# Layer 3's weights, masks and turned input made inside layer 1's norm and layer 2's tiles

## What was changed

The eight raw weights, the norm's scale and offset and the biases of layer 3 are loaded in layer 1's norm stage, behind layer 2's own loads, and the bias products are made there. Layer 2's slots split the weights (high parts on ScalarE in slots 0 to 4, low parts on VectorE in slots 1 to 8), fold the value bias, and make the masks on GpSimd (slots 10 to 12). As each tile of x is finished, the following slots take its moments, normalise, turn and split it, so h_hi and h_lo are made tile by tile; the pipeline has six slots after the last tile in place of three, and layer 3's preparation stage is left out. Within layer 2 the context's norm moves from VectorE to GpSimd, a copy of the context on GpSimd goes, the negation of the maxima is done by the reduction itself, and maxima, exponentials, reciprocals and weights are signalled for each of a tile's two sequences apart. The hardware loop becomes straight code. The diff, cut to its core:

```diff
+def last_weights(chip, tag, phases, score_scale, tensors, small, raws):
...
+    splits = [(i, k) for i in PHS for k in "kqvo"]
+    HI_SLOT = (0, 0, 0, 1, 1, 2, 3, 4)
+    LO_SLOT = (1, 2, 3, 4, 5, 6, 7, 8)
+    MASK_COUNT = (32, 16)
+    def norm_sync(sp):
+        for i, ph in enumerate(phases):
+            for k in "qkvo":
+                sp.dma_start(raw[i][k][:], ph[k][0].rearrange("(c p) n -> p c n", p=P)).then_inc(raw_in[i], 16)
+            for a in range(2):
+                sp.dma_start(gain[i][:, a, :], columns(ph["norm"][a]), allow_slow_non_contiguous=True).then_inc(gain_in[i], 16)
+        for i, ph in enumerate(phases):
+            for n, k in enumerate("qkv"):
+                sp.dma_start(cols[i][:, 2 * n:2 * n + 2], columns(ph[k][1]), allow_slow_non_contiguous=True).then_inc(cols_in, 16)
+    def norm_tensor(pe, offset_ps):
+        for i, ph in enumerate(phases):
+            pe.wait_ge(raw_in[i], 64)
+            pe.wait_ge(gain_in[i], 32)
+            for n, k in enumerate(ph["normed"]):
+                for x in range(QB):
+                    for c in range(CH):
+                        last = pe.matmul(offset_ps[:, i, 2 * n + x:2 * n + x + 1], raw[i][k][:, c, x * P:(x + 1) * P],
+                                         gain[i][:, 1, c:c + 1], start=c == 0, stop=c == CH - 1)
+            last.then_inc(offsets_made, 1)
+    def norm_vector(dve, offset_ps):
+        dve.wait_ge(cols_in, 96)
+        for i, ph in enumerate(phases):
+            n = QB * len(ph["normed"])
+            dve.wait_ge(offsets_made, len(phases))
...
+    def scalar(act, s):
+        if s == 0:
+            act.wait_ge(bias_done, 3)
+            for i, ph in enumerate(phases):
+                for c in range(CH):
+                    last = act.activation(bv_wide[:, i, c, :], chip.ident[:], ACT.Identity, bias=ph["bias_cols"][:, BV + c:BV + c + 1], scale=0.0)
+                last.then_inc(wide_done, 1)
+        for (i, k), slot in zip(splits, HI_SLOT):
+            if slot == s:
+                w = phases[i]["w"][k][0]
+                act.wait_ge(raw_in[i], 64)
+                if k in phases[i]["normed"]:
+                    act.wait_ge(gain_in[i], 32)
+                    for c in range(CH):
+                        last = act.activation(w[:, c, :], raw[i][k][:, c, :], ACT.Copy, scale=gain[i][:, 0, c:c + 1])
+                else:
+                    last = act.activation(w[:], raw[i][k][:], ACT.Copy)
+                last.then_inc(w_hi_done, 1)
+    def tensor(pe, s, half_ps):
+        if 1 <= s <= len(phases):
+            i = s - 1
+            pe.wait_ge(wide_done, i + 1)
+            if i > 0:
+                pe.wait_ge(bo_done, i)
+            for c in range(CH):
+                last = pe.matmul(half_ps, bv_wide[:, i, c, :], raw[i]["o"][:, c, :], start=c == 0, stop=c == CH - 1)
+            last.then_inc(bv_made, 1)
+    def vector(dve, s, half_ps):
+        if 2 <= s <= len(phases) + 1:
+            i = s - 2
+            dve.wait_ge(bo_in, 32)
+            dve.wait_ge(bv_made, i + 1)
+            dve.tensor_tensor(phases[i]["bo_row"][:], half_ps, phases[i]["bo_row"][:], ALU.add).then_inc(bo_done, 1)
+    def vector_low(dve, s):
+        for n, ((i, k), slot) in enumerate(zip(splits, LO_SLOT)):
+            if slot == s:
+                hi, lo = phases[i]["w"][k]
+                dve.wait_ge(w_hi_done, n + 1)
+                if k in phases[i]["normed"]:
+                    for c in range(CH):
+                        last = dve.scalar_tensor_tensor(lo[:, c, :], raw[i][k][:, c, :], gain[i][:, 0, c:c + 1], hi[:, c, :].bitcast(F32),
+                                                        ALU.mult, ALU.subtract)
+                else:
+                    last = dve.tensor_tensor(lo[:], raw[i][k][:], hi[:].bitcast(F32), ALU.subtract)
+                last.then_inc(w_lo_done, 1)
+    def gpsimd(pool, s):
+        if s == 10:
+            ready_masks(chip, pool, tag, 16, 16, head_pick, side_mask, tensors["head_mask"], tensors["vb"])
+        if s in (11, 12):
+            ph = phases[s - 11]
+            pool.wait_ge(mask_in, sum(MASK_COUNT))
+            pool.tensor_scalar(ph["mask_bias"][:], ph["masks"][:], -1.0, 10000.0, ALU.add, ALU.mult).then_inc(biases_made, 1)
+            pool.wait_ge(biases_made, s - 10)
+            pool.tensor_scalar(ph["masks"][:], ph["masks"][:], score_scale, None, ALU.mult).then_inc(masks_done, 1)
...
                 gather_moments(chip, dve, regathered)
+                beside["vector"](dve, offset_ps)
...
-                         lambda hooks: turn_input(chip, "l3ah", beside=hooks, bare=True), beside, place)
+        tensors = narrow_tensors(chip, "l3a", 16, 16, phases, True, keep, place)
+        with ExitStack() as raws:
+            layer2(chip, last_weights(chip, "l3p", phases, scale, tensors, beside["head_sync"], raws))
+        narrow_attention(chip, "l3a", 16, 16, phases, scale, True, None, beside, place, tensors)
...
+        def tiles(slot):
+            for n in range(NT + 6):
+                slot(n, n, n < NT, 1 <= n <= NT, 2 <= n <= NT + 1, 3 <= n <= NT + 2)
...
+                    t = done_tile(n, 2)
+                    if t is not None:
+                        if t > 0:
+                            pe.wait_ge(h_lo_done, t)
+                        if conv:
+                            pe.wait_ge(value_done, n)
+                        pe.wait_ge(ln_rows_done, t + 1)
+                        for c in range(CH):
+                            turn = pe.transpose(value_ps[:, D + c * P:D + (c + 1) * P], ln_rows[t % 2][:, c * P:(c + 1) * P], chip.ident[:])
+                        turn.then_inc(ln_turned, 1)
...
+                def spread_of_tile(t):
+                    own = slice(t, t + 1)
+                    pool.wait_ge(ln_gathered, t + 1)
+                    pool.tensor_scalar(ln_spread[:, own], chip.x_moments[:, own, 1], 1e-5, None, ALU.add).then_inc(ln_spread_done, 1)
+                    pool.wait_ge(ln_spread_done, 2 * t + 1)
+                    pool.tensor_tensor(ln_inverse[:, own], ln_spread[:, own], chip.minus_half[:], ALU.pow).then_inc(ln_inverse_done, 1)
+                    pool.wait_ge(ln_inverse_done, t + 1)
+                    pool.tensor_tensor(ln_spread[:, own], chip.x_moments[:, own, 0], ln_inverse[:, own], ALU.mult).then_inc(ln_spread_done, 1)
+                    pool.wait_ge(ln_spread_done, 2 * t + 2)
+                    pool.tensor_scalar(ln_away[:, own], ln_spread[:, own], -1.0, None, ALU.mult).then_inc(ln_away_done, 1)
                 def slot(n, j, conv, soft, attend, out):
-                    if conv:
-                        if attend:
-                            pool.wait_ge(value_made, n - 1)
-                        pool.tensor_copy(held[j % 2][:], tile_of(context, n)).then_inc(held_done, 1)
-                pool.wait_ge(ctx_in, 16)
-                tiles(pool, slot)
+                    if n + 2 < NT:
+                        pool.wait_ge(conv_made, n + 1)
+                        pool.tensor_scalar(normed[n % 2][:, 1, :], context[:, n + 2, :], chip.ctx_moments[:, n + 2, 0:1],
+                                           chip.ctx_inverse[:, n + 2:n + 3], ALU.subtract, ALU.mult).then_inc(context_done, 1)
+                    if done_tile(n, 1) is not None:
+                        spread_of_tile(done_tile(n, 1))
+                    last["gpsimd"](pool, n)
...
+                    t = done_tile(n, 2)
+                    if t is not None:
+                        act.wait_ge(ln_away_done, t + 1)
+                        if t > 1:
+                            act.wait_ge(ln_turned, t - 1)
+                        act.activation(ln_rows[t % 2][:], chip.x[:, t, :], ACT.Identity, bias=ln_away[:, t:t + 1],
+                                       scale=ln_inverse[:, t:t + 1]).then_inc(ln_rows_done, 1)
...
-                        act.wait_ge(top_done, n * 2)
-                        if attend:
-                            act.wait_ge(weight_a, n - 1)
-                            act.wait_ge(weight_b, n - 1)
-                        for i in range(NB):
-                            last = act.activation(expd[:, i, :], score_ps[:, i // CH, i % CH, :], ACT.Exp,
-                                                  bias=top[:, i:i + 1], accum_out=total[:, i:i + 1])
-                        last.then_inc(exp_done, 1)
+                        for b in range(HB):
+                            act.wait_ge(top_done, HB * (n - 1) + b + 1)
+                            if attend:
+                                act.wait_ge((weight_a, weight_b)[b], n - 1)
+                            for i in range(b * CH, (b + 1) * CH):
+                                final = act.activation(expd[:, i, :], score_ps[:, b, i % CH, :], ACT.Exp,
+                                                      bias=top[:, i:i + 1], accum_out=total[:, i:i + 1])
+                            final.then_inc(exp_done, 1)
...
+                    if t is not None:
```

(88 more changed lines are left out.)

178 lines of the change are left out of this document (118 added, 60 removed).

## The computation

```python
# layer 1 ends: x = layernorm(x + attention(x, ctx)) * gamma + beta
# layer 2, per pair of sequences seen as channels (64) by 256:
Mn = Wn @ inorm(x) + bn;  Mm = Wm @ inorm(ctx) + bm
A  = softmax(Mn^T Mm);    Ml = Wl @ ctx + bl
x  = Wo @ (Ml A^T) + bo + x
# layer 3: 16 heads of 16
h = layernorm(x, ln1_s, ln1_b); q, k, v = split(h @ w_qkv + b_qkv)
scores = q k^T / sqrt(16);  scores = scores * mask - 10000 * (1 - mask)
x = x + merge(softmax(scores) v) @ w_ao + b_ao
h = layernorm(x, ln2_s, ln2_b); q = h @ w_q + b_q; k, v = split(ctx @ w_kv + b_kv)
x = x + attention(q, k, v, cross_mask) @ w_co + b_co
x = x + gelu(layernorm(x, ln3_s, ln3_b) @ w1 + b1) @ w2 + b2
```

## Baseline

| what | value |
|---|---|
| time, median of 3 runs | 1922.35 us (1920.3 to 1923.6) |
| profiled execution, its own time | 1920.39 us |
| span of the profile | 1918.7 us |
| TensorE busy | 1733.9 us, 90% |
| VectorE busy | 982.9 us, 51% |
| ScalarE busy | 1004.5 us, 52% |
| GpSimd busy | 431.1 us, 22% |
| mean granted TensorE clock | 0.945 |

### Its profile

The page is one execution under the profiler, slowest core; times in us unless marked ns, Lnnn a source line. Parts: engine busy times, 40 slices in busy tenths (PEclk is TensorE's granted clock), DMA queues, the critical chain, the costliest instruction groups (busy, mean ns, idle before and its releaser), DMA issues. The chain is left out here.

```text
span 1918.7 us, 36466 instructions
## 1 busy us (share of the span) xinstructions
PE 1733.9 (90%) x14381; PEld 1473.1 (77%) x14381; DVE 982.9 (51%) x2122; ACT 1004.5 (52%) x1921; POOL 431.1 (22%) x447
## 2 busy tenths in 40 slices
PE   5999999999969999999999599799669789998698
PEld 4888888888858888888889488577447567776587
DVE  6444443444464444444443733677679646667422
ACT  4545555555424554555554344566537447776443
POOL 5000000000020000000000111245520248876400
PEclk8999999999979999999999799899879789999699
DMA  4000000000020000000000100100100200001001
GB/s 155 23 23 22 0 22 22 22 22 0 1 67 23 22 21 1 22 22 22 6 16 1 47 0 0 28 2 2 52 2 0 64 6 2 2 7 34 1 11 33
DMA packets 56474, 39.79 MB, mean 21 GB/s; under 512 B 13067, under 2 KB 55618, under 8 KB 56386
## 3 DMA queue, kind: packets, MB, share of 16 engines
q1 hardware_dynamic: 56386, 38.57, 6.8%
HBM read 36.46 MB, written 2.10 MB: 20 GB/s over the span
## 5 line engine op out<-in xcount | busy, mean ns | idle before, releaser
L679 DVE TENSOR_TENSOR l0a_c_lo<-l0a_c_ps,l0a_c_hi 128x512 fp32r<-128x512 f32 x128 | 88.6, 692 | 267.0 <-ACT l0a_c_hi L633 267.0
L621 ACT ACTIVATE l0a_weight_t<-l0a_t_ps 64x256 f32<-64x256 f32 x256 | 96.9, 378 | 230.7 <-PE l0a_t_ps L522 229.1
L718 DVE TENSOR_TENSOR x<-l0a_o_ps,x 128x1024 f32<-128x1024 f32 x64 | 78.4, 1224 | 202.8 <-PE l0a_o_ps L102 202.8
L542 PEld LDWEIGHTS l0a_c_ps<-l0a_weight_t,l0a_v 128*128 128x128 f32 x1024 | 135.2, 193 | 14.4 <-ACT l0a_weight_t L621 3.0
L100 PE MATMUL l0a_o_ps<-l0a_wo_hi,l0a_c_hi 128*128 128x256 f32 x512 | 144.2, 282 | 0.0
L101 PE MATMUL l0a_o_ps<-l0a_wo_lo,l0a_c_hi 128*128 128x256 f32 x512 | 143.8, 281 | 0.0
L102 PE MATMUL l0a_o_ps<-l0a_wo_hi,l0a_c_lo 128*128 128x256 f32 x512 | 143.7, 281 | 0.0
L102 PE MATMUL l0a_v_ps<-l0a_wv_hi,ctx_lo 128*128 128x256 f32 x512 | 143.6, 280 | 0.0
L100 PE MATMUL l0a_v_ps<-l0a_wv_hi,ctx_hi 128*128 128x256 f32 x512 | 143.6, 280 | 0.0
L101 PE MATMUL l0a_v_ps<-l0a_wv_lo,ctx_hi 128*128 128x256 f32 x512 | 143.0, 279 | 0.0
L542 PE MATMUL l0a_c_ps<-l0a_weight_t,l0a_v 128*128 128x128 f32 x1024 | 136.8, 277 | 1.7 <-ACT l0a_weight_t L621 1.7
(11 more groups left out here) (428 smaller groups left out, 4871.0 us busy)
## 6 DMA issues: line engine op xcount, KB each, us to landing
l0a_raw<-in_L_xattn_wq_dram SPq DMA_DIRECT2D x32, 128.0 KB, 2.3
l0a_raw<-in_L_xattn_wk_dram SPq DMA_DIRECT2D x32, 128.0 KB, 2.3
l0a_raw_v<-in_L_xattn_wv_dram SPq DMA_DIRECT2D x16, 256.0 KB, 3.1
l0a_raw_o<-in_L_xattn_wo_dram SPq DMA_DIRECT2D x32, 128.0 KB, 2.6
l0a_wo_all<-in_L_xattn_wo_dram SPq DMA_DIRECT2D x2, 2048.0 KB, 8.3
ctx_rows<-in_ctx_dram SPq DMA_DIRECT2D x4, 512.0 KB, 6.6
x<-in_x_dram SPq DMA_DIRECT2D x4, 512.0 KB, 9.0
l0m_raw<-in_L_xattn_w_fc_dram SPq DMA_DIRECT2D x2, 1024.0 KB, 6.6
```

The source lines that it names most:

```text
L542: last = pe.matmul(by_tile[:, m, b, :, :], v[(j - HP) // HP % 2][:, m * HB + b, p * K:(p + 1) * K], weight_t[:, m, b, :, :].rearrange("p a ...
L621: last = act.activation(weight_t[half, :, :, a, :], t_ps[half, 0:GT // 2 * P] .rearrange("p (m b q) -> p m b q", b=HB, q=SEQ), ACT.Copy)
L679: dve.tensor_tensor(c[p][1][:], c_ps[:], c[p][0][:].bitcast(F32), ALU.subtract).then_inc(c_lo, 1)
L718: dve.tensor_tensor(chip.x[:, rows, :], o_ps[:], chip.x[:, rows, :], ALU.add).then_inc(added, 1)
```

## Timing with the edit

The kernel now needs 1.0% less time.

The changed kernel takes 1902.5 us (median of 4, 1901.75 to 1903.43) against 1922.97 us before (1920.3 to 1924.36): ratio 0.990, 95% interval 0.9887 to 0.9913, 20.5 us less. The profiled execution took 1903.43 us, its span is 1901.7 us.

The account below looks back on a forecast made before the run. Serial preparation between layer 2's last add and layer 3's first projection, 39.1 us, was taken as the bound. Terms -31 + 6 + 4 - 2 = -23 us, hedged to -21, gave 1901 us, range 1888 to 1914.

Parts of the forecast that it names:

- 30 to 32 us go, all on the path: Between layer 2's last add and layer 3's first projection: of 39.1 us serial preparation, 30 to 32 us go.
- What stays: Behind layer 2's last add: one tile's statistics, norm, turn and split, and one change of stage, 7 to 9 us.
- 6 us more in layer 1's norm: Layer 1's norm: eighteen more load issues at 0.60 us, landing, offset products and bias adds end it near 1409 us.
- Layer 2 4 us more in sum: Layer 2's slots: tile work about even, low halves of weights in early slots; together 4 us more.
- about even: Layer 2's slots of 5.65 us: VectorE's work given up and work taken on about balance per slot.
- the signals perhaps removing a wait: Layer 2's slots: signals by sequence may remove a wait; no size given.
- the low halves of the weights: VectorE in layer 2's early slots: eight low halves, up to 0.88 us each, cost 5 to 7 us.
- the sum: Whole kernel: -31 + 6 + 4 - 2 = -23 us, hedged to -21.
- 2 us gained where TensorE stays at its higher clock: Into layer 3: TensorE keeps its higher clock from layer 2, 2 us gained.
- The way to a slower kernel: Layer 2's sixteen slots: added ScalarE and GpSimd steps lengthen each by over 2 us, about 1928 us; slower, chance 0.03.
- the hedge: Whole kernel: the summed -23 us was hedged to -21 us.

## Afterwards

### Why the prediction was right in the time, and where its terms were wrong

The forecast was 1901 us (1888 to 1914), faster; measured were 1902.5 us, 20.5 us less than before. The main cause is the serial preparation between layer 2's last add of x and layer 3's first projection, called the stretch below: 39.07 us before, 5.93 us after.

- **"30 to 32 us go, all on the path": right, 33.1 us; the stretch became that much shorter.** With the turn of the input alone put back the kernel took 1911.8 us (stretch 14.8 us); with the weights, biases and masks alone put back, 1920.2 us, no faster than before (34.9 us). The two halves ran beside each other, so moving the shorter one away gains little alone, and moving the weights alone leaves 9 us more than moving both. What stays was put at 7 to 9 us and is 5.9.
- **"6 us more in layer 1's norm": right, 5.2 us, for the reason given.** The new loads stood last in the queue and TensorE waited 23.45 us for them. Issued first, they leave the norm at 24.95 us against 24.06 before.
- **"Layer 2 4 us more in sum": the step that failed; it was 9 us, of other parts.** The slots (one new tile each) were called about even, with the signals perhaps removing a wait, and 5 to 7 us were put down to the low halves of the weights on VectorE in the early slots. In fact the signals for each of a tile's two sequences, put into the kernel before together with the negation inside the reduction, took 9.1 us off: slots of 5.15 us instead of 5.65, mainly since VectorE's reciprocals no longer wait for a tile's last exponential (5.0 us of waits in 60 before, 0.3 with them). The norm, turn and split of a tile put 0.5 us back into each slot: 5.24 us without them in the changed kernel, 5.75 with them. 0.33 us of that is one subtraction ahead of the copy that TensorE waits for. The weights hardly touch the steady slots: with them and without the tile's work a slot is 5.24 us.
- **What the sum left out is the pipeline's filling, 7.2 us longer from layer 2's first TensorE work to its first add of x.** Two bias products shared one PSUM half, and TensorE waited for VectorE between and behind them, 3.6 us, and went on at a granted clock of 0.50 (1.2 GHz) for the next 5.1 us; with both made in one slot, the way from first score to first add fell from 19.45 to 13.69 us. With no work for the weights in these slots it is 11.87 us, so their splits take about 2 us there and not 5 to 7. And GpSimd came to the first context norm only after three more powers; put ahead of them, the first convolution came after 2.63 us instead of 5.56. With both remedies and the loads first the kernel took 1892.0 us.
- **"2 us gained where TensorE stays at its higher clock": wrong.** At layer 3's start the granted clock is 0.51, the 1.2 GHz level, and a projection's matmul takes 0.63 us, as in the kernel before; in the 5.8 us ahead of it TensorE was busy for 1.25. With idle transposes there it is 1.00, 0.39 us a matmul, and the way from the first projection to the first masked score is 2.2 us shorter. So the clock is worth what the forecast said, but in the changed kernel it had fallen by then.
- **The way to a slower kernel, slots longer by over 2 us,** needed ScalarE and GpSimd to set the slot's length. It didn't come: GpSimd is busy 37 of 65 us and a slot grew from 5.65 to 5.75 us.

So the sum came near (-23 forecast, hedged to -21; -20.5 measured, -19.4 by the stages one by one) since one large term was right. The rest is in part luck: two terms were wrong in one direction, 5 us too little for layer 2 and 2 us too much for the clock, and were partly met by the 2 us more that the stretch gave and by the hedge.

### What to carry to other kernels

When serial preparation is spread into a pipeline, price three places apart: the steady slot, where work ahead of the operation that the next engine waits for counts and other work hardly does (0.33 us a slot for one subtraction, under 0.1 us for the weights); the first slots, where one shared buffer or one late engine stops everybody (5.8 and 2.9 us); and the stage whose queue takes the loads, where the order of issue decides (4 us). A stretch in which two chains run beside each other shrinks only by what both give up, so ask for each part what the other would leave. Before pricing added work as "about even", ask for what the slot waits now: in the kernel before, VectorE waited 5.0 us in 60 for exponentials, and signals by sequence, with the negation's move, were worth 9.1 us there. In the changed kernel, whose slots hold more work, putting back the signals per tile costs only about 4 us between the adds, so such gains don't simply add to others.

### What the hardware showed that was not expected

A large GpSimd memset on SBUF stretched a VectorE operation beside it that reads and writes SBUF. In the kernel with only the input's turn put back the timeline shows:

```profile
1479.84 3.60 DVE L2358 TENSOR_SCALAR l_weight<-l_expd,l_inv 128x256 f32<-128x256 f32 x2
...
1480.13 2.82 POOL L1805 MEMSET l3a_vb<- 128x3264 f32 x1
```

The pair of VectorE takes 0.62 us in other slots; that slot was 7.58 us instead of 5.24. The Trainium skill, GPSIMD Engine Reference, section 1 (Specifications), says that GpSimd's SBUF interfaces are shared with VectorE, with contention for some kinds of VectorE instruction. The trace agrees that there is one, 3.60 us against 0.62. It doesn't touch every instruction: in the changed kernel the same memset (2.82 us from 1483.15) ran beside VectorE operations that read PSUM, and these took what they take elsewhere:

```profile
1483.46 1.29 DVE L2329 TENSOR_REDUCE l_top<-l_score_ps 128x2 f32<-128x512 f32 x2 [0.83 <-PE l_score_ps L2171]
...
1485.39 0.68 DVE L2345 COPY l_weight_t<-l_turned_ps 128x512 f32<-128x512 f32 x1
```

That slot was 5.75 us, as the others. So where in the slot the memset falls decided what it cost; which property of the stretched instruction brings the contention, no run here tells.

The context's norm of one tile, 128x256 in float32, takes 0.40 us on VectorE and 1.22 us on GpSimd. A steady slot hides it (5.24 us with the weights and this norm on GpSimd, 5.15 in the kernel before with the signals by sequence); the first convolution waited for it.
